# A two-block transformer layer on one core: the second feed-forward in other memory, the projections with norm tiles of their own

**Profile.** One profiled execution on the slowest core, in us unless ns is written; L12 is line 12 of the kernel. 1 busy time (PEld: TensorE's weight loads), 2 busy tenths in 40 slices (PEclk: granted clock), 3 DMA queues, 4 the chain that ended last, 5 costly groups with the idle time before them and its releaser, 6 DMA issues.

```text
span 2935.2 us, 84453 instructions
## 1 busy us (share of the span) xinstructions
PE 2585.4 (88%) x34932; PEld 1625.4 (55%) x34932; DVE 1949.4 (66%) x4280; ACT 1784.5 (61%) x2791; POOL 1462.9 (50%) x2448
## 2 busy tenths in 40 slices
PE   2769899898999989899898989989898998989777
PEld 0335647465564746557474664747456474655636
DVE  6267584867858486684857758485775848577473
ACT  1246657575665756567585666757566575756545
POOL 3026536363562736447273654727365373736436
PEclk9879999999999989899999999999999999989879
DMA  1000000000000000000000000000000000000000
GB/s 40 1 4 2 9 2 6 5 3 9 2 9 1 6 5 2 9 2 6 5 6 5 2 9 1 6 5 6 5 2 9 2 6 5 6 5 2 5 1 6
DMA packets 20567, 16.41 MB, mean 6 GB/s; under 512 B 1857, under 2 KB 19937, under 8 KB 20065
## 3 DMA queue, kind: packets, MB, share of 16 engines
q1 hardware_dynamic: 20192, 11.02, 1.3%
HBM read 6.82 MB, written 4.19 MB: 4 GB/s over the span
## 4 chain that ended last, share of the span: by engine, by line
PE 75%; DVE 15%; ACT 5%; issue 2%; POOL 1%; DVEq 0%; ACTq 0%
PE scores_b L1178 11%; PE out_a L993 4%; PE scores_a L971 4%; PE peaks_b L1244 4%; PE peaks_a L935 3%; PE scores_a L974 3%; PE scores_b L536 3%; PE peaks_a L939 3%; PE out_b L1210 3%; PE out_b L1212 3%; PE out_b L1211 3%; PE scores_b L537 3%; PE scores_b L538 3%; PE peaks_b L1139 2%; PE peaks_b L1239 2%
## 5 line engine op out<-in xcount | busy, mean ns | idle before, releaser
L891 POOL TENSOR_TENSOR pl<-scratch,ph 128x256 f16<-128x256 f32 x1280 | 819.5, 677 | 226.5 <-ACT ph L531 226.5
L881 POOL TENSOR_TENSOR kql<-scratch,kqh 128x256 f16<-128x256 f32 x512 | 325.4, 676 | 879.1 <-ACT kqh L531 879.1
L847 POOL TENSOR_TENSOR km<-front_space,head_rows 96x256 f16<-96x256 f16 x512 | 297.0, 620 | 336.8 <-DVE front_space L1527 240.1
L1325 ACT ACTIVATE front_space<-scores_a 128x512 f32<-128x512 f32 x448 | 265.9, 593 | 233.3 <-PE scores_a L974 232.8
L1625 DVE TENSOR_REDUCE tops<-peaks_b 128x2 f32<-128x1024 f32 (+2 forms) x384 | 320.8, 863 | 116.1 <-PE peaks_b L1148 115.3
L1406 ACT ACTIVATE scratch<-scores_b 128x1024 f32<-128x1024 f32 x320 | 327.4, 1023 | 112.5 <-PE scores_b L1188 91.0
L1473 DVE TENSOR_REDUCE amin<-peaks_a 128x2 f32<-128x512 f32 (+1 forms) x448 | 305.9, 683 | 75.9 <-PE peaks_a L939 73.0
L531 ACT ACTIVATE ph<-scratch 128x1024 f16<-128x1024 f32 x320 | 337.7, 1055 | 4.2
L1210 PE MATMUL out_b<-vbh,ph 128*128 128x65 f16 x2560 | 284.8, 194 | 0.0
L1212 PE MATMUL out_b<-vbh,pl 128*128 128x65 f16 x2560 | 284.2, 193 | 0.0
L1211 PE MATMUL out_b<-vbl,ph 128*128 128x64 f16 x2560 | 283.7, 192 | 0.0
(11 more groups left out here) (319 smaller groups left out, 6749.7 us busy)
## 6 DMA issues: line engine op xcount, KB each, us to landing
x_in<-in_L_attn_a_x SPq DMA_DIRECT2D x16, 256.0 KB, 2.9
out<-x_b SPq DMA_DIRECT2D x16, 256.0 KB, 2.3
kqh<-in_L_attn_b_Wkv SPq DMA_DIRECT2D x1, 1024.0 KB, 4.9
scratch<-in_L_attn_b_Wq SPq DMA_DIRECT2D x1, 512.0 KB
wout<-in_L_attn_b_Wout SPq DMA_DIRECT2D x1, 512.0 KB
scratch<-in_L_attn_a_Wqkv SPq DMA_DIRECT2D x1, 192.0 KB
nv_sb<-in_L_attn_b_null_kv SPq DMA_DIRECT2D x12, 4.0 KB
wproj<-in_L_attn_a_Wproj SPq DMA_DIRECT2D x1, 64.0 KB
```

The source lines that it names most:

```text
L847: ins = nc.gpsimd.tensor_tensor(km[0:ROWS, kt % 3, g * GR + j:g * GR + j + 2, :], ka4[0:ROWS, g, kt * P:(kt + 1) * P].unsqueeze(1).broadca ...
L881: ins = nc.gpsimd.tensor_tensor(kql[:, a % 8 // 4, pair_of(a), s], raw[:, a % 8, s], kqh[:, a % 8 // 4, pair_of(a), s], ALU.subtract)
L891: ins = nc.gpsimd.tensor_tensor(pl[:, f % RING, s], pf[:, f % 3, s], ph[:, f % RING, s], ALU.subtract)
```

**Starting point.**

- time, median of 3 runs: 2933.9 us (2932.67 to 2934.98)
- profiled execution: 2937.34 us, span 2935.2 us
- granted TensorE clock, mean: 0.945
- PE (TensorE matmul) busy: 2585.4 us, 88%
- DVE (VectorE) busy: 1949.4 us, 66%
- ACT (ScalarE) busy: 1784.5 us, 61%
- POOL (GpSimd) busy: 1462.9 us, 50%
- chain that ended last: PE 75%, DVE 15%, ACT 5%, issue 2%

**Reference program.**

```python
def reference(x, ...):                      # x: 16 x 512 x 128, float32
    x = x + attn_a(layernorm(x))            # 16 heads of 8, window 128 and every 64th key
    x = x + ffn(layernorm(x))
    x = x + attn_b(layernorm(x))            # 16 heads of 64, q and k normalised, norm again inside
    x = x + ffn(layernorm(x))
    return x

def ffn(x):
    xr = mu_r * x + (1 - mu_r) * x_prev     # x_prev: the row before
    xk = mu_k * x + (1 - mu_k) * x_prev
    return sigmoid(xr @ W_r.T) * (square(relu(xk @ W_k.T)) @ W_v.T)
```

**Patch.** The back feed-forward's intermediates move from `scratch` into `pl`, the ring of the exponentials' low halves, and its PSUM from three banks to the two of Z0 (the third product overwrites the first bank's content). The projections get a set of norm tiles of their own (`PB`), and apply the second norm in place. The front's result has two tiles, `x_f[:, 0]` and `x_f[:, 1]`, written in turn; the copy on ScalarE is gone. `xq` gets a tile. The wait of the projections for `BK.f_done` is replaced by waits of single steps on what they overwrite. The orders of all engines (WEAVE, LAG) are new; each holds the same steps.

```diff
 LAG = {
-    "SP": {"F": 282, "P": 108, "Z": 174, "S": 80, "V": 32},
+    "SP": {"F": 10, "P": 108, "Z": 116, "S": 80, "V": 32},
     "POOL": {"F": 125, "P": 108, "Z": 116, "S": 80, "V": 32},
-    "PE": {"F": 120, "P": 108, "Z": 117, "S": 81, "V": 32},
-    "ACT": {"F": 120, "P": 107, "Z": 118, "S": 80, "V": 32},
-    "DVE": {"F": 122, "P": 108, "Z": 119, "S": 80, "V": 32},
+    "PE": {"F": 96, "P": 85, "Z": 120, "S": 81, "V": 32},
+    "ACT": {"F": 94, "P": 84, "Z": 120, "S": 80, "V": 32},
+    "DVE": {"F": 113, "P": 98, "Z": 127, "S": 80, "V": 32},
 }
...
-        x_next = sb("x_next", [P, T, D])
-        x_f = sb("x_f", [P, T, D])
+        x_f = sb("x_f", [P, 2, T, D])
+        xq = sb("xq", [P, S])
...
-        BK = Stream("back", scratch, [Z0[:, 0:512], Z0[:, 512:1024], Z1[:, 0:512]])
+        PB = Norm("proj")
+        low_space = pl[:].rearrange("p n s -> p (n s)").bitcast(F32)
+        BK = Stream("back", low_space, [Z0[:, 0:512], Z0[:, 512:1024], Z0[:, 0:512]],
+                    low_space[:, 7 * S:8 * S].rearrange("p (t d) -> p t d", t=T))
...
@@ GpSimd, scores
                             pool.wait_ge(b_phi, at(b_phi, f + 1))
+                            if f == 0 and now[0] > 0:
+                                pool.wait_ge(BK.f_done, at(BK.f_done, 0))
...
@@ TensorE, free_ring, b_sum, free_peaks
                         if m < 0:
+                            if now[0] > 0:
+                                pe.wait_ge(b_exp, at(b_exp, 0))
                             return
...
+                        if k == 0 and now[0] > 0:
+                            pe.wait_ge(b_normed, at(b_normed, 0))
...
                         if m == 0:
+                            if now[0] > 0:
+                                pe.wait_ge(BK.f_done, at(BK.f_done, 0))
                             return
...
@@ ScalarE, proj
-                        if kind == "stats" and a == 1:
-
-                            act.wait_ge(FR.f_done, at(FR.f_done, 1))
-                            if now[0] > 0:
-                                act.wait_ge(b_added, at(b_added, 0))
-                            copy(x_f[:], x_next[:]).then_inc(x_copied, 1)
                         if kind == "stats":
-                            root(BK, a)
+                            root(PB, a)
...
                         if kind == "qk":
                             act.wait_ge(b_proj, at(b_proj, a + 1))
+                            if a == 0 and now[0] > 0:
+                                act.wait_ge(b_pv, at(b_pv, 0))
...
@@ VectorE, proj
-                        if kind == "stats":
-                            if a == 2:
-                                v.wait_ge(BK.ln_ready, at(BK.ln_ready, 1))
-                            else:
-                                v.wait_ge(x_copied, at(x_copied, 1))
-                                if now[0] > 0:
-                                    v.wait_ge(BK.f_done, at(BK.f_done, 0))
-                            ln_stats(BK, BK.xn if a == 2 else x_f)
...
+                        x_p = x_f[:, now[0] % 2]
+                        if kind == "stats" and a == 1:
+                            v.wait_ge(FR.f_done, at(FR.f_done, 1))
+                            ln_stats(PB, x_p)
...
                         if kind == "qk":
                             v.wait_ge(b_sq, at(b_sq, a + 1))
+                            if a == 0 and now[0] > 0:
+                                v.wait_ge(b_plo, at(b_plo, 0))
+                            if a == 6 and now[0] > 0:
+                                v.wait_ge(b_filled, at(b_filled, 0))
```

More of the change, by code:

```diff
@@ L57 @@
     "SP": (
+        "ZZZZZZZZZZZZZZZZZZZZZZZZZZZZZZZZZZZZZZZZZZZZZZZZZZZZZZZZZZFFFFFFFFFFFFFFFFFFFFFFFFFFFFFFFFFFFFFF"
         "FFFFFFFFFFFFFFFFFFFFFFFFFFFFFFFFFFFFFFFFFFFFFFFFFFFFFFFFFFFFFFFFFFFFFFFFFFFFFFFFFFFFFFFFFFFFFFFF"
-        "FFFFFFFFFFFFFFFFFFFFFFFFFFFFFFFFFFFFFFFFZZZZZZZZZZZZZZZZZZZZZZZZZZZZZZZZZZZZZZZZZZZZZZZZZZZZZZZZ"
-        "ZZPPPPPPPPPPPPPPPPPPPPPPPPPPPPPPPPPPPPPPPPPPPPPPPPPPPPPPSSSSSSSSSSSSSSSSSSSSSSSSSSSSSSSSSSSSSSSS"
+        "FFPPPPPPPPPPPPPPPPPPPPPPPPPPPPPPPPPPPPPPPPPPPPPPPPPPPPPPSSSSSSSSSSSSSSSSSSSSSSSSSSSSSSSSSSSSSSSS"
@@ L61 @@
         "VVVVVVVVVVVVVVVV"),
     "POOL": (
-        "FPPPPPPPPPPPPPPPPPPPPPPPPPPPPPPPPPFFFFFFFFFFFFFFFFFFFFFFFFFFFFFFFFFFFFFFFFFFFFFFFFFFFFPPPPPPPPPP"
-        "PPPPPPPPPPPSSSSSSSSSSSSSSSSSSSSSSSSSSSSSSSSSSSSSSSSFFFFFFFFFFFFFFFFFFFFFFFFFFFFFFFFFFFFFFFFFFFFF"
-        "FFFFFFFFFFFFFFFFFFFFFFFFFFFFFFFFFFFFFFZZZZZZZZZZZZZZZZZZZZZZZZZZZZZZZZZZZZZZZZZZZZZZZZZZZZZZZZZZ"
+        "FFFFFFFFFFFFFFFFFFFFFFFFFFFFFFFFFFPPPPPPPPPPPPPPPPPPPPPPPPPPPPPPPFFFFFFFPPPFFFFFFPPPPPPPPPPPPPPP"
+        "PFFFFFFPPPPSSSSSSSSSSSSSSSSSSSSSSSSSSSSSSSSSSSSSSFFFFFFFFFFFFFFFFFFFFFFFFFFFFFFFFFFFFFFFFFFFFFFF"
@@ L66 @@
+        "FFFFFFFFFFFFFFFFFFFFFFFFFFFFFFFFFFSSFFZZZZZZZZZZZZZZZZZZZZZZZZZZZZZZZZZZZZZZZZZZZZZZZZZZZZZZZZZZ"
         "VVVVVVVVVVVVVVVV"),
     "PE": (
[L68 to L71, removed]
+        "FPFPFPFFZZZPFPFFFPPFPFFFFPFFFFZZFFFPFPFZFPPZFFFFFPFPFZFPPPFZFPPZFPFZFFZFFPPPPZFPFFFFPZFFPPFZFPZF"
@@ L72 @@
+        "FFPFZZSSFZZFFFZSSFFZFSSFZSSFZFSSZFVZSSFFZSSFVZSSFFZFFSSZFSSZFFFVFZZSSFFFVFZZSSFFVFSSFVZFSSVSSZFF"
+        "FFZVSSFFFVSSFFFVZSSZVSSZZFFFFFVSSFFFFVZZFFPPPPVFFZZFVFFPPVFFFPPFZPFZPFZFFZPFPPFFPFFPFFPFFPPFPFZZ"
+        "ZZZFPPPFFZZZPFFF"),
     "ACT": (
-        "PPPPPPPFFFFFFFFPPFFPPPFFPPPPPPFFFFPPPFFFFFFFFFFPPPPFFFPFPPPPPFFFFFFPPPFFFPPFFFPFFFFFFPPPFFFFFFFF"
-        "PPFPPFFFFFFPPPPPZZZZZZZZZZZZZZZZFFFFFPZFFFPFFFPPFFFSFFFSSFFFSSFFFSSFSSSFSSFFSSSFSSSSSFFFSSFFSZZZ"
-        "ZZZZZZZZZZZFFSSFFSSZFFSSSFFSFFFZSSFZSSFFFZZSSFFFSZZSFFSZZFFZZFFFFZZFFFZZFFFFZZZZZFZZZFFZZFFZZFFP"
+        "PFPFFFZZPPFFPPFFFFPFFFFFFFFFPPPPPFFFFFFPFFFFFPPPPFPPFFFPPFFPPFFFFFFPPPFFFPPFFFZZZZZZZZZZZZZZZZPZ"
@@ L76 @@
+        "PFFFSFFFSSFFFSSFFFSSFSFSSSFFSSFSSSFFFSSFFSFFZZZZZZZZZZZZZZSFFZSFFSFFSFFFSZSFSZSFFFSSFFFSSFFZZSFF"
+        "SSSZZFFFFSSFFFSPZZFFFSSZZFFPPPFFFFFFZZPPPPPZZPFFFFFFFFPPPFFPPFFZZZZZPPPPFFFFZZZPPPFFFFZZPFFFFFFP"
         "VVVVVVVVVVVVVVVV"),
     "DVE": (
-        "FZZZFFPFPFPFPPFFFPPPPFFPPPPFFPFFPPPFFFFPPFFPPPFFPFFFFPFPPPPPFFPPFFFPFFFPZFPZFFPZFFFPZFFFPZPFFFZF"
-        "FFPPPFFFFFFZPFPZPPFFZPZPPFFFZPZFFFPFZFFPFFFPZZPFFFPZFFFZZFFFFFFZZFFFFZZVZVZVZZZZVVVVZZVFFFFFFVFF"
-        "FFFFFFFFFFFFFVFFFFFVVFFFVFFVFFFFVFFVFFFFFFZZZZZZZZZZZZZZZZZZZZFFZZZFFZZFSSSSSSSSSSSSSSSSSSSSSSSS"
+        "ZPPFFPFFPFFPPPFFZZFFPPFFZZZPPFFPFFFFPFPZZPFFPPPFFFPFFFPFPFFZZZFFFPFFFZPPZFFFPPFFFZFFFFFFPPFZPPPZ"
@@ L81 @@
+        "FFPZPPPZFFFPZFFFPPFZFFPPZPPFFFZZFFFZPPZZFFFZZZFFFFFFZFFFFZZVZZZFFFFFFZZZVZVZZVVFFFFFFFFFFFFFFFVF"
+        "FFFFVFFFVFFVFFFVFVFFPFFFVPFFVFPFFVPFFPVFFVFFFPPFPFPFPFFZZZZZZZZZZZZZZZZZSSSSSSSSSSSSSSSSSSSSSSSS"
         "SSSSSSSSSSSSSSSS"),
@@ L202, in program @@
         raw = scratch[:].rearrange("p (n s) -> p n s", s=S)
-        xq = norm_space[:, 0:S]
         rn = norm_space[:, 0:S]
@@ L301, in program @@
         rden_b = sb("rden_b", [P, T])
-        xn2 = x_b
         w_loaded = sem("w_loaded")
@@ L389, in program, with __init__ @@
         b_added = sem("b_added")
-        x_copied = sem("x_copied")
-        class Stream:
-            def __init__(self, name, space, banks):
+        class Norm:
+            def __init__(self, name, xn=None):
                 def own(part):
@@ L400, in __init__, with own @@
                 self.rstd = sb(f"{name}_rstd", [P, T])
-                self.xn = sb(f"{name}_xn", [P, T, D])
+                self.xn = sb(f"{name}_xn", [P, T, D]) if xn is None else xn
+                self.var_ready = own("var_ready")
+                self.rstd_ready = own("rstd_ready")
+                self.ln_ready = own("ln_ready")
+                self.turned = own("turned")
+        class Stream(Norm):
+            def __init__(self, name, space, banks, xn=None):
+                def own(part):
+                    return sem(f"{name}_{part}")
+                super().__init__(name, xn)
                 self.mixed = space[:, 0:2 * S].rearrange("p (k s) -> p k s", k=2)
@@ L407, in __init__ @@
                 self.banks = banks
[L408 to L411, removed]
                 self.f_xt = own("f_xt")
@@ L424, in program @@
         FR = Stream("front", front_space, [SA, TA, OA])
-        BK = Stream("back", scratch, [Z0[:, 0:512], Z0[:, 512:1024], Z1[:, 0:512]])
+        PB = Norm("proj")
+        low_space = pl[:].rearrange("p n s -> p (n s)").bitcast(F32)
+        BK = Stream("back", low_space, [Z0[:, 0:512], Z0[:, 512:1024], Z0[:, 0:512]],
+                    low_space[:, 7 * S:8 * S].rearrange("p (t d) -> p t d", t=T))
         last_sem = BK.f_done
         xh_a, xl_a = [FR.xn[:].rearrange("p t d -> p (t d)").bitcast(F16)[:, j * S:(j + 1) * S] for j in range(2)]
-        xqh, xql = [BK.xn[:].rearrange("p t d -> p (t d)").bitcast(F16)[:, j * S:(j + 1) * S] for j in range(2)]
+        xqh, xql = [PB.xn[:].rearrange("p t d -> p (t d)").bitcast(F16)[:, j * S:(j + 1) * S] for j in range(2)]
         def steps_a():
@@ L513, in program @@
```

(58 more changed lines are left out.)

**After the run.** Run time went down by 8.4%.

| | before | after |
|---|---|---|
| time, median (4 runs each) | 2934.44 us (2932.67 to 2937.85) | 2687.86 us (2686.31 to 2688.98) |
| ratio | | 0.9158 (0.9142 to 0.9174) |
| span of the profiled execution | 2935.2 us | 2686.0 us |
| granted TensorE clock, mean | 0.945 | 0.971 |
| PE busy / idle | 2585.4 / 349.8 us | 2507.0 / 179.0 us |

The kernel is 246.6 us faster. The span fell by 249.2 us; of that, TensorE's idle time gave 170.8 us and its busy time 78.4 us, with the same 34932 matmuls. The second part is mostly the clock: by the mean clocks 2585.4 x 0.945 / 0.971 = 2516 us, an estimate, which is 69 of the 78.4 us.

The account below looks back on a forecast made before the run. TensorE was taken to bound the kernel nearly everywhere except around the back feed-forward; 60% of at most 14.5 us, about 9 us, over 15 periods is 135 us, so 2934 - 135 = about 2800 us, between 2745 and 2870.

Parts of the forecast that it names:

- the direction: Whole kernel: faster, with chances of 0.87 for faster, 0.03 for the same and 0.10 for slower.
- what fills the hole: Around the back feed-forward: projection products can fill TensorE while VectorE and ScalarE carry the feed-forward.
- The change takes the dependence out: Projections' norms need only the front's result, so they can run during the attention before; part of about 9 us a period.
- the cap: Stretch of 32 us around the back feed-forward: at most about 14.5 us a period can go, from idle time and clock.
- The idle term: Same 32 us stretch: TensorE busy 22.1 us, so 9.9 us of idle time a period.
- the clock term: Same 32 us stretch: its 22.1 us of matmul would be some 17.5 us at full clock.
- The discount: Other stretches are nearly full and the relay on VectorE stays, so 60% is taken, about 9 us a period.
- one relay: Stretch around the back feed-forward: one serial chain of residual add, feed-forward, copy, two norms, first projection product at 1408.0 us.
- The copy of 0.63 us a period: Copy of the front's result x_f, read as following the feed-forward: its 0.63 us goes too.
- The added waits: Waits on the last weighted products and exponentials: harmless, since these come before the feed-forward; no size given.
- The rival: Feed-forward steps fall behind projection steps, hand-overs and first peaks wait: 3 us a period lost, about 2980 us; slower 0.10.

Follow-up runs that it names:

- the fenced rule's: The kernel before, its memory and waits, with orders remade by one rule keeping projections behind the previous sequence's last feed-forward, score and value steps: 2991.85 us, ratio 1.020.

**Why the prediction was right or wrong.**

**The main cause.** The change lets a sequence's projections stand, in the engines' fixed orders, beside the feed-forward and the end of the attention of the sequence before, and the new orders use that. TensorE's hole around the feed-forward goes: 32 us with 22.1 us of matmul at a clock of 0.79 become stretches that are busy 28.7 of 29.5 us and 29.6 of 30.1 us at 1.00. Per period 11.1 us of idle time and 5.8 us of busy time at a low clock disappear, 16.9 us in all. With orders made anew by one rule on the new memory (each engine takes, of the steps that are ready, the one that stands first in the new order), a fence that forbids just this overlap took the kernel from 2731.8 to 2993.7 us. These 261.9 us price the overlap under that rule, whose orders are 43.9 us slower than the new ones without the fence and 60 us slower than the old ones with it; that they are near the measured gain of 246.6 us is partly chance. Of them 189.0 us came back when only the overlap with the output product and the feed-forward was allowed.

**Right: the direction, and what fills the hole.** The prediction said that the projections' products can fill TensorE while VectorE and ScalarE carry the feed-forward. The trace shows it: during the 29.5 us of the feed-forward TensorE works on the projections' products and the front's.

**Right in one sense, wrong in another: "The change takes the dependence out".** The dependence had to go, but its removal alone brings nothing: the new memory and waits with the old orders took 2933.4 us (ratio 0.9997). The engines still took their steps in the written order. The Trainium skill states this in "PSUM — Partial Sum Buffer", section "Engine vs sequencer instructions": the queues of ScalarE, VectorE and GpSimd are strictly first in, first out, and matmuls start and complete in program order. The run agrees: with the wait gone, the projections' statistics still began right behind the feed-forward, 16.1 us after its first add (1378.74 to 1394.83).

**Wrong: the size.** The failed step is "Other stretches are nearly full, and the relay on VectorE stays, so I take 60%, about 9 us", and the cap of "at most about 14.5 us a period" ahead of it. 16.9 us were measured.

- The cap counted only the stretch of 32 us: 9.9 us idle and 22.1 - 17.5 = 4.6 us of clock. Even in full it gives 2934 - 15 x 14.5 = 2716 us, below the stated range and still 29 us above the measured time. But a period of before had 15.75 us of idle in all, some 6 of them outside that stretch, and the new orders, which are new for the whole period, left 4.6 us in total. The idle term came out at 11.1 instead of 9.9 us, and the busy time, which stands for the clock term, at 5.8 instead of 4.6.
- The discount had no row behind it. The relay on VectorE does stay, and even stretches from 16.6 to 29.5 us because VectorE does steps of the projections and the front between its own; but it is off the path, since TensorE is full beside it. A full neighbouring stretch is no obstacle either: the steps that come into the hole leave their old place, and the period shrinks to what TensorE has to do. That floor can be had from the trace of before: 155.9 us busy less 4.6 us of clock, 151.3 us a period, an estimate. After has 154.7.

**Wrong: one relay.** The hole was read as one chain, feed-forward, copy, norms, first product. The chain names one releaser at a time. TensorE's own waits in the same 32 us already showed three: 5.0 us for the feed-forward, 3.2 us for the front's first row maxima and value tile and 1.5 us for the projections' norms. The runs bear it out. On the new memory and in the old orders, the norms moved ahead alone gave 2936.4 us and made the wait for the front grow to 6.5 us, the feed-forward moved among the projections alone gave 2935.0 us with 8.8 idle us in 32 at 0.79, held now by the front's first steps and the projections' norms. The orders that gained spread all of them at once, the front's first steps beside the attention's last products and the feed-forward beside the projections. Which of these moves the gain cannot do without was not shown.

**The clock.** In before, behind a gap of 3.66 us, the 128x512 f16 matmuls start 0.43 us apart, and from 1392.27 us on 0.21 to 0.22 us apart. The granted clock of the two stretches is 0.50 and 1.00; these are the two levels of 1.2 and 2.4 GHz. The Trainium skill, "TensorE: Matmul & The Clock Gate", section "Wait — 56ns, not 53.3ns?", gives 426.7 and 215.7 ns for this size, and the trace agrees. The rows of before around it (start us, us, engine, line, operation), and the two stretches (busy time by engine, then granted clock):

```profile
1386.17 1.11 PE L903 MATMUL peaks_b<-ident,back_xn 128*128 128x128 f32 x4 [3.66 <-DVE scratch L1446]
1387.08 0.63 PE L536 MATMUL scores_a<-front_xn,wa4h 128*128 128x512 f16 x1
1387.51 0.63 PE L537 MATMUL scores_a<-front_xn,wa4l 128*128 128x512 f16 x1
...
1392.27 0.38 PE L536 MATMUL scores_a<-front_xn,wa4h 128*128 128x512 f16 x1
1392.48 0.38 PE L537 MATMUL scores_a<-front_xn,wa4l 128*128 128x512 f16 x1
```

```profile
1386.00:1391.35 5.35, 5.18 (x13) 2.45 (x14) 4.16 (x8) 2.46 (x4) 5.35 (x11) 0.50 0.01 3
1391.35:1396.00 4.65, 3.32 (x23) 2.35 (x22) 2.90 (x4) 3.26 (x6) 3.71 (x9) 1.00 0.00 0
```

After's TensorE is 78.4 us less busy for the same matmuls. That part could not have been had in full by itself: with extra matmuls, their results thrown away, in the old hole the clock rose to 0.99 over the periods and the kernel's own matmuls were busy 2503.3 us, but the time fell by 31.5 us only. The time without work of its own grew from 15.8 to 18.9 us a period: the feed-forward, most of whose steps are on VectorE and ScalarE, still took 14.8 us there, against 16.6. In after TensorE is full beside the feed-forward, so its shorter matmuls can shorten the period; what they are worth there by themselves was not measured.

**Small terms.** The copy of 0.63 us a period was said to go as gain; without it and with the old orders nothing changed. It did not follow the feed-forward either, as the prediction read it: it ran from 1397.41 to 1398.04 us, beside the feed-forward's last add, which ended at 1397.84. The added waits were said to be harmless, and under the old orders they are, since they are in the same run; under the new orders they were not priced. The rival, feed-forward steps held up behind projection steps, with 2980 us, did not come about with after's orders. That orders can cost as much is real: on the new memory, the old orders with the feed-forward moved among the projections, and the projections' norms and first products pushed into the front's first steps, gave 2973.7 us.

**Open.** How the fence's price divides between the scores and the values was not separated. That no better order exists in the old memory was not shown; the old order and the fenced rule's were tried there, 2934.4 and 2991.85 us. The old wait could not be put back into after's orders, in which projection steps stand ahead of the feed-forward that the wait is for; this was not tried.

**What to carry to other kernels.**

Where engines run fixed orders, a dependence that is taken out can be worth nothing until the orders use it, and orders that need it gone cannot run while it is there: price the two together, as the bottleneck's busy time per period at full clock plus a small rest, here 151.3 us, worked out from the trace of before when the result was known, and 154.7 reached. Before you call a hole a chain, list all that the bottleneck waits for in it; if two relays stand side by side, to remove one shows nothing, and that is no proof that it didn't matter. A strand off the path may grow longer, here from 16.6 to 29.5 us, and the kernel still gain.

**What the runs showed of the hardware.**

The clock's loss came back in each period, and did not stay at the kernel's start: two stretches of 6 us of before ran at 0.55 and 0.50, the 32 us around the feed-forward, taken again at steps of one period, had mean clocks of 0.73 to 0.95 in all 15 periods, and TensorE's busy time of the whole kernel was 2585.4 us against 2507.0 us for the same matmuls. Extra matmuls whose results are thrown away made this kernel 1.2% faster (2901.88 us, ratio 0.9881).
